# Sorting inside the dense rounds, gathering node rows in input order, and dividing the recurrent unit 25 to 24

## The edit

The sort is written as a generator: in each of the rounds -1 to 31 of the dense phase VectorE does some of its steps between the dense ones. In the rounds 9 to 22 TensorE does one transposition of the lists in PSUM bank 2, which the dense rounds also use. POOL starts at once with the x rows, in input order, for source and target side by side with the source index as a 65th word, stores them block by block as a table `edge_x`, and gathers these whole rows once the sorted order is known. The index gather falls away. Layer 0 takes its rows from there by a ScalarE copy. The flags of the order by source move from the end of layer 0's values to the start of layer 1, and the scan of layer 0 keeps its flags in `stage` and not in `nst`, where the payload lies. The dense GRU is divided 25 to 24 where it was 19 to 30.

```diff
-GRU0, DSTB = 19, -(-T * XF // 512)
+GRU0, DSTB = 25, -(-T * XF // 512)
+TURN0, TURNS, DECODE, AHEAD = 9, 14, 30, 32
...
             def body(at_):
+                decode = at_.known and at_.round >= DECODE
                 if at_.has(-4):
...
+                if decode and stop[0] == "lists":
+                    stop[0] = None
+                if at_.known:
+                    sort_some(20 if at_.turn() is not None else 2)
                 if at_.has(-3):
                     scaled(at_, -3, two(2), dcol(D_BC[1]), wide(rs3), n_r3, n_f3)
                     shifted(at_, -3, 1, rs3, n_f3, n_a3)
+                if at_.turn() is not None:
+                    assert stop[0] == "turn"
+                    stop[0] = None
+                    sort_some(1)
...
+                if at_.known:
+                    sort_some(6)
                 if at_.has(-1):
...
+                if at_.known:
+                    sort_some(2)
...
+                if at_.known:
+                    sort_some(5 if at_.turn() is not None and at_.turn() % 2 else 3)
...
+                if at_.turn() is not None:
+                    after(pe, n_f3, at_, -3)
+                    sort_turn(pe, at_.turn())
...
                     after(pe, n_f3, at_, -3)
+                    if at_.turn() is not None:
+                        pe.wait_ge(s_read, at_.turn() + 1)
                     split(2, dv[:, D_WC[1]:D_WC[1] + P], h1b[at_.ring(-2, 2)], n_z3)
...
+            pool.wait_ge(ld_keys, 32)
+            for t in range(T):
+                for d, ends in ((0, src_t), (1, dst_t)):
+                    nc.gpsimd.indirect_dma_start(
+                        rows_x[:, t, d * XF:(d + 1) * XF], None, x, bass.IndirectOffsetOnAxis(ap=ends[:, t:t + 1], axis=0)
+                    ).then_inc((got_even, got_odd)[t // BT % 2], 16)
...
+                if t > BT and t % BT == 4:
+                    put_block(t // BT - 1)
+                if t == BT * (EB - 1):
+                    exchange_lists()
+            put_block(EB - 1)
             pool.wait_ge(lists_read, 1)
-            gather(at_step(src_d), src.rearrange("(n o) -> n o", o=1), at_step(idx_d), got_src)
-            pool.wait_ge(got_src, ALL)
-            gather_blocks([(lambda t: xg[:, 0, t, :], x, at_step(src_d)),
-                           (lambda t: xg[:, 1, t, :], x, at_step(key_d))], x_in)
+            pool.wait_ge(put_x, 16 * EB)
+            gather_blocks([(lambda t: rows_x[:, t, :], edge_x, at_step(idx_d))], x_in)
             pool.wait_ge(put_edges, 16)
             gather(lambda t: pay_s[:, t, :], edge_tab, at_step(idx_s), got_pay)
```

More of the change, by code:

```diff
@@ L38 @@
 PAY = 2 + BONDF
+XROW = 2 * XF + 1
 SORT_T, HEAD = 256, 64
@@ L52 @@
 K_IOTA = 4 * P + 6
-K_EDGE = K_IOTA + 512
+K_EDGE = K_IOTA + P
 K_JUNK = K_EDGE + T
@@ L98, in build @@
         edge_tab = dram("edge_tab", (EP, PAY), F32)
+        edge_x = dram("edge_x", (EP, XROW), F32)
         sort_s = dram("sort_s", (EP, PAY), F32)
@@ L117, in build @@
         dv = sb("dv", D_END)
-        r1 = sb("r1", T * HF)
+        r1 = sb("r1", T * XROW)
         r2 = sb("r2", T * HF)
@@ L193, in build @@
                                                                           "lists_read"))
-        got_src, got_pay, put_pay, put_pos, got_pos = (sem(n) for n in ("got_src", "got_pay", "put_pay", "put_pos",
+        put_x, got_pay, put_pay, put_pos, got_pos = (sem(n) for n in ("put_x", "got_pay", "put_pay", "put_pos",
                                                                         "got_pos"))
@@ L211, in build @@
         sc = sem("sc")
-        pw = r1[:, 0:V_END]
+        pw = r2[:, 0:V_END]
         fill = alpha[:, 0:128]
@@ L219, in prep_sp @@
         def prep_sp(sp):
-            sp.dma_start(kc[:], consts).then_inc(ld, 16)
+            sp.dma_start(kc[:, 0:K_EDGE], consts[:, 0:K_EDGE]).then_inc(ld, 16)
+            sp.dma_start(kc[:, K_EDGE:K_END], consts[:, K_IOTA + 512:K_IOTA + 512 + 2 * T]).then_inc(ld, 16)
             sp.dma_start(wt[:], weights).then_inc(ld, 16)
@@ L239, in prep_dve_ @@
             turned = r3[:, 2 * T:2 * T + 256].rearrange("p (f h) -> p f h", h=HEADS)
-            dve.wait_ge(ld, 48)
+            dve.wait_ge(ld, 64)
             for t in range(2):
@@ L276, in prep_pe_ @@
             mm = nc.tensor.matmul
-            pe.wait_ge(ld, 48)
+            pe.wait_ge(ld, 64)
             mm(ps[:, 0, 0:1], pw[:, V_DW:V_DW + P], pw[:, V_DF:V_DF + 1], start=True, stop=True)
@@ L326, in build, with sorted_so_far, counted @@
         odd = r3[:, 5120:5121]
-        s_turn, s_turned, s_dv = sem("s_turn"), sem("s_turned"), sem("s_dv")
+        s_turn, s_turned, s_read, s_dv = sem("s_turn"), sem("s_turned"), sem("s_read"), sem("s_dv")
+        rows_x = r1[:].rearrange("p (t c) -> p t c", c=XROW)
         n_dv = [0]
-        turns = [0]
-        def chain_dv(dve, ins):
+        def sorted_so_far(dve):
+            dve.wait_ge(s_dv, n_dv[0])
+        def counted(ins):
             ins.then_inc(s_dv, 1)
             n_dv[0] += 1
-            dve.wait_ge(s_dv, n_dv[0])
@@ L336, in sort_start, with edge_lists @@
-        def sort_start(dve):
+        def edge_lists(dve):
             v = nc.vector
-            keyf, mag = lay_f[:, 0:2 * T], lay_g[:, 0:2 * T]
-            edge_i, gray, bit = lay_h[:, 0:T], lay_i[:, 0:P], lay_i[:, P:P + 7 * P // 7]
             dve.wait_ge(ld_keys, 32)
+            v.tensor_copy(rows_x[:, :, 2 * XF].bitcast(I32), src_t)
             v.tensor_copy(pay_si[:, :, 0], src_t)
[L343 to L371, removed]
@@ L373, in sort_dve @@
+            v.tensor_copy(pay_si[:, :, 1], dst_t).then_inc(pay_ready, 1)
         def sort_dve(dve):
             v = nc.vector
-            cur = [1]
+            cur = [0]
             def exchange(width, mirrored):
@@ L384, in exchange @@
                     hi, ohi = hi[:, :, ::-1], ohi[:, :, ::-1]
+                sorted_so_far(dve)
                 v.tensor_tensor(olo, lo, hi, ALU.min)
-                chain_dv(dve, v.tensor_tensor(ohi, lo, hi, ALU.max))
+                yield
+                counted(v.tensor_tensor(ohi, lo, hi, ALU.max))
                 cur[0] = 1 - cur[0]
[L389 to L393, removed]
+                yield
@@ L394, in turn, with turned @@
+            def turned(n, sign):
                 o = pair[1 - cur[0]].rearrange("p (g c) -> p g c", g=4)
-                i = ps[:, turns[0] % 2, :].rearrange("p (g c) -> p g c", g=4)
+                i = ps[:, 2, :].rearrange("p (g c) -> p g c", g=4)
+                dve.wait_ge(s_turned, n + 1)
                 if sign is None:
-                    chain_dv(dve, v.tensor_copy(o, i))
+                    m = v.tensor_copy(o, i)
                 else:
-                    chain_dv(dve, v.tensor_tensor(o, i, sign.unsqueeze(1).broadcast_to([P, 4, P]), ALU.mult))
+                    m = v.tensor_tensor(o, i, sign.unsqueeze(1).broadcast_to([P, 4, P]), ALU.mult)
+                m.then_inc(s_read, 1)
+                dve.wait_ge(s_read, n + 1)
@@ L400, in turn @@
                 cur[0] = 1 - cur[0]
-            sort_start(dve)
+            keyf, mag = lay_f[:, 0:2 * T], lay_g[:, 0:2 * T]
+            edge_i, gray, bit = lay_h[:, 0:T], lay_i[:, 0:P], lay_i[:, P:2 * P]
+            v.tensor_copy(edge_i, k(K_EDGE, T))
+            yield
+            v.memset(pair[0][:], FAR)
+            yield
+            v.tensor_copy(keyf[:, 0:T], dst_t)
+            yield
+            counted(v.tensor_copy(keyf[:, T:2 * T], src_t))
+            yield
+            sorted_so_far(dve)
@@ new lines, in sort_dve @@
+            v.tensor_single_scalar(lay_i[:, 0:2 * T], keyf, float(MID), ALU.is_lt)
+            yield
+            counted(v.tensor_single_scalar(keyf, keyf, float(MID), ALU.subtract))
+            yield
+            sorted_so_far(dve)
+            counted(v.scalar_tensor_tensor(out=keyf, in0=keyf, scalar=-1.0, in1=keyf, op0=ALU.mult, op1=ALU.max))
+            yield
+            sorted_so_far(dve)
+            counted(v.tensor_single_scalar(mag, keyf, float(LIFT), ALU.add))
+            yield
@@ new lines, in sort_dve @@
+            sorted_so_far(dve)
+            v.tensor_single_scalar(lay_i[:, 0:2 * T], lay_i[:, 0:2 * T], 31, ALU.logical_shift_left)
+            yield
+            counted(v.tensor_single_scalar(mag, mag, IDX_BITS, ALU.logical_shift_left))
+            yield
+            sorted_so_far(dve)
+            counted(v.tensor_tensor(mag, mag, lay_i[:, 0:2 * T], ALU.bitwise_or))
+            yield
+            sorted_so_far(dve)
+            counted(v.tensor_tensor(pair[0].bitcast(I32).rearrange("p (l t) -> p l t", l=2)[:, :, 0:T],
+                                    mag.rearrange("p (l t) -> p l t", l=2),
+                                    edge_i.unsqueeze(1).broadcast_to([P, 2, T]), ALU.bitwise_or))
@@ new lines, in sort_dve @@
+            yield
+            sorted_so_far(dve)
+            counted(v.tensor_single_scalar(lay_h[:, 0:1], edge_i[:, 0:1], 2, ALU.logical_shift_right))
+            yield
```

(191 more changed lines are left out.)

29 lines of the change are left out of this document (6 added, 23 removed).

## The program it belongs to

```python
# attention, per layer: h += relu(layer_norm(gat_conv(h)))
e = leaky_relu(alpha_s[src] + alpha_d[dst], 0.2)
alpha = exp(e - segment_max(e, dst)[dst]) / segment_sum(...)[dst]
out = mean_over_heads(segment_sum(xh[src] * alpha, dst)) + b
# messages, four times, h starts as x:
msg = einsum('eij,ej->ei', (attr @ W_bond + b_bond).reshape(-1, d, d), h[nbr])
h = gru_cell(segment_sum(msg, dst), h)
```

## Baseline

| | us |
|---|---|
| time, median of 3 runs (4882.46 to 4884.81) | 4883.27 |
| the profiled execution | 4864.22 |
| its span | 4862.4 |
| sorted lists stored from | 171.48 |
| x rows gathered (last landing on the chain) | 969.19 |
| last logits of layer 0 on VectorE | 1064.97 |
| softmax of layer 0 begins | 1072.31 |
| last values of layer 0 on VectorE, next VectorE instruction | 1209.39, 1258.47 |
| last block of h rows gathered for layer 1 | 1850.05 |
| last store of the stage of 13 + 30 GRU blocks | 3079.59 |

### One profiled run, no edit

One profiled execution on the slowest core, in us unless ns is written; L12 is line 12 of the kernel. 1 busy time (PEld: TensorE's weight loads), 2 busy tenths in 40 slices (PEclk: granted clock), 3 DMA queues, 4 the chain that ended last, 5 costly groups with the idle time before them and its releaser, 6 DMA issues.

```text
span 4862.4 us, 40621 instructions
## 1 busy us (share of the span) xinstructions
PE 3598.8 (74%) x11204; PEld 1889.9 (39%) x11204; DVE 3356.9 (69%) x4040; ACT 1761.6 (36%) x2740; POOL 3164.9 (65%) x3159
## 2 busy tenths in 40 slices
PE   2599999766288762775788888797887898788650
PEld 2244444456143362442343333333443444344330
DVE  6666666318577704997487787698799699789740
ACT  0366666324266610003566666212211311311230
POOL 0477777777377777722777777773774776477276
PEclk9999999758699955557899999898999999899875
DMA  2122333230131152101211111301651452254000
GB/s 61 35 87 96 104 99 107 94 128 6 57 113 59 42 180 87 61 31 56 69 44 46 39 32 30 52 1 34 36 35 42 31 39 36 38 39 37 35 13 12
DMA packets 215437, 272.82 MB, mean 56 GB/s; under 512 B 92932, under 2 KB 148196, under 8 KB 212724
## 3 DMA queue, kind: packets, MB, share of 16 engines
q1 hardware_dynamic: 113700, 218.31, 13.3%
q0 software_dynamic: 101584, 52.75, 12.5%
HBM read 105.87 MB, written 132.84 MB: 49 GB/s over the span
## 4 chain that ended last, share of the span: by engine, by line
POOL 32%; DVE 25%; issue 20%; PE 13%; ACT 6%; DMA 2%; DVEq 1%; ACTq 0%; SPq 0%; POOLq 0%
POOL r L2601 15%; DVE r L1883 6%; POOL nst L2575 4%; POOL h_tab L2583 4%; PE ps L1856 4%; POOL small L2575 4%; POOL out L2583 4%; DVE r L1301 2%; DVE r L1787 2%; DVE r L1764 2%; DVE r L1182 2%; ACT r L1717 1%; ACT r L1700 1%; DVE r L1760 1%; DVE r L385 1%
## 5 line engine op out<-in xcount | busy, mean ns | idle before, releaser
L2601 POOL DMA_INDIRECT r<-agg_tab,small x588 | 570.6, 970 | 362.5 <-issue 192.1
L1856 PE MATMUL ps<-l,stage 128*128 128x512 f32 x1176 | 539.6, 602 | 19.5 <-DVE alpha L1875 19.5
L2575 POOL DMA_INDIRECT r<-x_tab,small x392 | 398.4, 1016 | 129.3 <-issue 127.9
L2601 POOL DMA_INDIRECT r<-x_in,small x392 | 396.7, 1012 | 126.8 <-issue 124.6
L1638 PE MATMUL ps<-r,wt 128*128 128x512 f32 x496 | 281.4, 650 | 140.7 <-ACT r L1709 139.1
L2583 POOL DMA_INDIRECT x_tab<-r,small x196 | 202.5, 1033 | 220.6 <-ACTq L1458 158.8
L1856 PEld LDWEIGHTS ps<-l,stage 128*128 128x128 f32 x1176 | 213.8, 192 | 244.1 <-issue 214.2
L1760 DVE TENSOR_TENSOR r<-r 128x512 f32<-128x512 f32 x248 | 172.0, 694 | 188.5 <-ACT r L1700 187.6
L2583 POOL DMA_INDIRECT h_tab<-r,small x196 | 209.5, 1069 | 132.5 <-ACTq L1451 70.4
L1717 ACT ACTIVATE r<-r,wt 128x512 f32<-128x512 f32 x248 | 179.0, 722 | 310.1 <-DVE r L1787 310.1
L1652 PE MATMUL ps<-r,wt 128*128 128x512 f32 x496 | 275.5, 639 | 21.3 <-DVE r L1770 21.3
(11 more groups left out here) (386 smaller groups left out, 8702.6 us busy)
## 6 DMA issues: line engine op xcount, KB each, us to landing
h_tab<-r SPq DMA_DIRECT2D x49, 512.0 KB, 3.7
r<-x_in SPq DMA_DIRECT2D x49, 256.0 KB, 2.9
x_tab<-stage SPq DMA_DIRECT2D x49, 256.0 KB, 3.7
x1d_tab<-stage SPq DMA_DIRECT2D x49, 256.0 KB, 4.0
stage<-r SPq DMA_DIRECT2D x14, 896.0 KB, 4.8
r<-x1d_tab SPq DMA_DIRECT2D x49, 256.0 KB, 2.6
ht_dram<-r SPq DMA_DIRECT2D x7, 1792.0 KB, 7.7
r<-ht_dram SPq DMA_DIRECT2D x7, 1792.0 KB, 7.5
```

The source lines that it names most:

```text
L1856: t = mm(ps[:, 3 + 2 * r + j, :], lhs, uw4[:, 2 * r + j, :], start=True, stop=True)
L2575: nc.gpsimd.indirect_dma_start(rows(t), None, table, bass.IndirectOffsetOnAxis(ap=index(t), axis=0)).then_inc(done, 16)
L2601: nc.gpsimd.indirect_dma_start(rows(t), None, table, bass.IndirectOffsetOnAxis(ap=index(t), axis=0)).then_inc((got_even, got_odd)[t // BT ...
```

## Measured

Change in run time: -3.1%.

| | before | after |
|---|---|---|
| time, median of 4 runs each | 4882.86 us (4877.14 to 4884.81) | 4729.34 us (4724.25 to 4735.47) |
| span of the profiled execution | 4862.4 us | 4725.2 us |
| last store of the dense rounds issued | 922.29 us | 806.63 us |
| scan of layer 0 begins | 1266.10 us | 1100.04 us |
| first rows of layer 0 scattered by POOL | 1323.40 us | 1157.92 us |

The ratio is 0.9688 with a 95% interval of 0.9671 to 0.9705: the change takes 153.5 us off. In the two traces the spans differ by 137.2 us; the profiled execution of before, 4864.22 us, lay some 19 us under its median.

A forecast was written before the change was run, and what follows sets the result against it. VectorE's lone sort, then TensorE's dense rounds until about 923 us, set the stretch, and POOL's edge_tab gather holds the layer until 1250 us. Sum: 4883 - 135 (earlier scatter) + 38 - 20 (division) = 4766 us, range 4705 to 4835.

The forecast's parts named there:

- Length of the woven rounds: Dense rounds with the sort woven in: estimated 65 us of stretch, so dense ends at 843 us and not 923.
- Start of the dense rounds: Dense phase of the changed kernel: its rounds start at about 28 us, the sort no longer ahead of them.
- POOL and the payload: Layer 0: POOL, with as many gathers begun at the start, is done near 1107 us; first scatter at about 1191 us.
- The division: Recurrent stages: six blocks lengthen the first by 91 us, layer-1 logits end 38 us later, the second gives back only 20.
- the strongest way to the other side: Dense rounds: woven sort costs all 145 us it took alone, dense ends at 923 us, division loses 18 us: 4901 us.

## Review

### Why the prediction was right, and which terms were off

The measured time, 4729.34 us, is 37 us under the 4766 us that was forecast and inside the range of 4705 to 4835 us. The mechanism that was forecast is the one that the runs show. That the sum came so close is partly luck: its two largest errors, 54 us too much stretch of the rounds and 19 us too early a start of them, have opposite signs.

The main cause of the 153 us is that VectorE's sort no longer stands ahead of the dense rounds, and this works because POOL no longer needs the sorted order to begin. With the sort alone put back ahead of the dense rounds, and all else kept, the kernel took 4829.48 us against 4725.16 us: 104.3 us. With the sort woven but POOL kept waiting for the order, it took 5106.73 us in its one run, 225 us more than before. So the weaving needs the early gathers. The early gathers pay by themselves as well: with the sort put back the kernel was still 52.5 us faster than before.

Point by point:

- Length of the woven rounds. The prediction added 65 us of stretch, since about 6 us of sorting on top of 8.9 us of dense work "is more than 14.15 us" a round, and since the turns would make TensorE and VectorE wait for each other. This term was mis-sized. By the forecast's own numbers the work over 14.15 us makes only 18 us (24 rounds of 0.75 us), so some 47 us were put on the waits of the turns, the rounds in which TensorE also transposes the lists of the sort. From the first to the last store of the first layer's rows the dense phase took 696.2 us before (206.25 to 902.45) and 707.4 us after (80.70 to 788.10): 11.2 us. Steady rounds are 14.55 us apart (14.15 was an average over the 53), and the 14 rounds with a turn follow each other by 15.0 and 16.0 us in turn, 15.5 on average. Dense steps and sort together fill VectorE almost whole (46.54 of 50 us busy, 14.4 us of such a round), but they fit: a round with a turn grew by about 0.9 us, the handshake of TensorE and VectorE included.
- Start of the dense rounds. The prediction said 28 us; the first product of them came at 46.57 us. TensorE was at its preparation until 35.5 us and then waited 9.33 us for the first node rows. That took back some 19 of the 54 us. The rounds ended 115.7 us earlier (806.63 for 922.29 us), where 80 were forecast.
- POOL and the payload. The forecast had POOL done near 1107 us, so that layer 0 would no longer stand 48 us for the payload of the edges (1209.39 plus 0.69 to 1258.47 us before). This held: POOL issued its last store of the stage at 1098.66 us, and the scan of layer 0 began at 1100.04 us, 166.1 us earlier, which is 115.7 and 48.4 and 2 more. The earlier POOL does most of the 48 us, but not all: the store landed 6.9 us after its issue, near 1105.6 us, and the flags took 7.6 us before (1258.47 to 1266.10 us). Had they still stood between the payload and the scan, the scan would have begun near 1113 us, some 13 us later. That split is an estimate from these rows and was not run.
- The division. The prediction had it cost 38 us, since six blocks more make the first recurrent stage longer and the logits of layer 1 behind it take up only part of that, and give 20, a loss of 18 us. The sign and the mechanism were right. With 19 and 30 blocks put back the kernel took 4713.97 us, 11.2 us less. The traces of these two kernels put the loss at 54.6 and the gain at 40.3 us. Both terms were too small. The 38 us do not even follow from the forecast's own terms: 91 us, plus seven blocks of logits at 17.6 us, less the 164.2 us that the logits took before (1715.95 to 1880.18 us) make 50 us. The logits of layer 1 do take up part of the delay, at about 14.5 us a block where before they waited for POOL's blocks 35 us apart: they took 116.4 us, 47.8 less. But the first recurrent stage grew by 98.7 us for its six blocks (323.0 to 421.7 us) and not by 91. The second stage gives 40 us and not 20: 24.5 us are the gap between POOL's gather of the rows for the messages (x1) and their first product, which was the forecast's 20; 8.6 us are a wait for the payload's load, which the forecast did not have and which now lies hidden in a wait of 71.69 us for the x1 gathers; most of the rest is scatter of single executions.
- What the prediction named as the strongest way to the other side, the woven sort costing the rounds all of the 145 us that it took alone, was far off: it cost 11.2. Its 4901 us was also summed wrongly. With the dense rounds ending at 923 us the forecast's own stages put the first scatter at 1271 us (923 + 142 + 142 + 64), 55 us before 1326, so that the case would have been 4846 us. The kernel with the sort put back is this case, with dense rounds to 914.27 us, and took 4829.48 us.

What stays open: the two traces differ by 137.2 us, the medians by 153.5 and 156.8 us. The profiled execution of before was 19 us faster than its median, and no second trace of that kernel exists. But from the scan of layer 1 to the end the kernel with 19 and 30 blocks put back runs the same stages with the same division, and there it took 2684.8 us where that execution took 2668.3: 16.5 us, so most of the 19 seem to lie there; what made that execution faster is open. It also means that the second stage's gain of 40 us would be 24 if it were counted against that execution. By difference of the medians, the early gathers with the moved flags are worth 156.8 - 104.3 + 11.2 = 63.7 us. In the kernel with the sort put back, which has them, the scan of layer 0 began 58.5 us earlier than before (1207.64 for 1266.10 us), 8.0 us of it by an earlier end of the dense rounds.

### What to carry to other kernels

Look for an engine that is alone at work ahead of a stage in which it has idle time, and count both in the period of the stage: here 14.4 us of work a round, the sort included, fitted where a round had been 14.55 us, at a cost of 0.9 us. Before such work is spread out, find who waits for its result; it comes later (the lists were stored at 392 us and not at 172 here), and the change pays only if that engine first gets work that does not need it. When blocks are moved between two stages to fill waits, look at the far end too: past the point where the second stage meets the transfers it feeds on, a block moved out of it buys only idle time.

### What the runs showed of the hardware

POOL's gathers slow down beside some VectorE work and not beside other. POOL's timeline of the kernel after, first while VectorE is idle, then while it multiplies and adds the values of layer 0:

```profile
820.30 0.94 POOL L2660 DMA_INDIRECT nst<-edge_tab,small  x1 [0.30 <-issue]
821.55 0.94 POOL L2660 DMA_INDIRECT nst<-edge_tab,small  x1 [0.30 <-issue]
...
1085.10 0.97 POOL L2660 DMA_INDIRECT nst<-edge_tab,small  x1 [0.30 <-issue]
1086.37 1.97 POOL L2660 DMA_INDIRECT nst<-edge_tab,small  x1 [0.30 <-issue]
1088.64 0.97 POOL L2660 DMA_INDIRECT nst<-edge_tab,small  x1 [0.30 <-issue]
1089.92 1.97 POOL L2660 DMA_INDIRECT nst<-edge_tab,small  x1 [0.30 <-issue]
```

The same gather takes 0.94 us or up to 1.97 us, and the window from 1000 to 1050 us has 28 POOL instructions where that from 850 to 900 us has 40. The 50 gathers from 1004 to 1094 us, beside those values, took 1.51 us on average. Next to the sort, whose minima and maxima also read two operands in SBUF, there is little of it: with the sort put back ahead of the dense rounds, the 117 gathers from 12 to 165 us ran beside the sort alone and took 1.00 us on average, none over 1.30 us. The Trainium skill, page "SBUF — State Buffer", section "SBUF: two separate sides", says that VectorE and GpSimd share a pair of ports under an exclusive lock, and that a VectorE operation with two SBUF inputs takes it only against a GpSimd operation that reads SBUF. The gathers beside the values agree in direction, at up to about 1 us a gather; those beside the sort show that two such inputs alone do not tell the cost here. The sort's operations are also shorter (0.42 us for 1.22 us), and whether their length or their operands make the difference was not run.

A busy TensorE did not always have the full clock. In the dense rounds it was busy 48.30 of 50 us at a granted clock of 1.00, which is 2.4 GHz; in the logits of layer 1, with products of 24 columns and transposes of 128, it was busy 49.72 of 50 us at 0.50, which is 1.2 GHz, for the whole window from 1700 to 1750 us. The clock had fallen before these products began: from 1600 to 1650 us, at the end of the first recurrent stage, TensorE was busy 24.14 of 50 us at a mean of 0.72.
